# The output projection of an attention block in one fp32 pass, in place of three fp32r passes

**Trace summary.** How to read it: one execution, slowest core, us unless ns; L and a number is a source line. 1 busy time by engine, 2 the same in 40 slices (tenths; PEclk the granted TensorE clock), 3 DMA queues, 4 the chain that set the end, 5 groups by cost and what they waited for, 6 DMA issues and landing times. The chain is left out here.

```text
span 285.5 us, 4777 instructions; the slowest of 8 cores (278.3 to 285.5 us)
## 1 busy us (share of the span) xinstructions
PE 245.9 (86%) x1482; PEld 215.6 (76%) x1482; DVE 240.5 (84%) x498; ACT 139.5 (49%) x242; POOL 210.3 (74%) x237
## 2 busy tenths in 40 slices
PE   7679967859788999899999999998898688789785
PEld 7663656749577987798799689877888577789774
DVE  2369998997798999899999998999986988968940
ACT  2035642354747788554757583735444542335310
POOL 7025487963997679989779998789799898653641
PEclk9689997797999999999999999999999999979957
DMA  6993000020002000000300000100100000000010
GB/s 139 294 329 136 0 1 0 2 73 2 0 2 73 1 0 2 0 5 0 110 3 0 1 2 0 39 0 1 41 0 37 2 0 0 34 7 37 2 54 19
DMA packets 3488, 10.36 MB, mean 36 GB/s; under 512 B 644, under 2 KB 900, under 8 KB 3208
## 3 DMA queue, kind: packets, MB, share of 16 engines
q1 hardware_dynamic: 3464, 10.06, 11.1%
HBM read 7.96 MB, written 2.10 MB: 35 GB/s over the span
## 5 line engine op out<-in xcount | busy, mean ns | idle before, releaser
L1292 PE MATMUL bank<-wgu_hi,tailT_hi 128*128 128x352 f32 x128 | 43.0, 336 | 5.4 <-issue 3.4
L1292 PE MATMUL bank<-wgu_lo,tailT_hi 128*128 128x352 f32 x128 | 41.6, 325 | 0.0
L1292 PE MATMUL bank<-wgu_hi,tailT_lo 128*128 128x352 f32 x128 | 41.5, 324 | 0.0
L1292 PEld LDWEIGHTS bank<-wgu_hi,tailT_hi 128*128 128x128 f32 x128 | 24.3, 190 | 8.1 <-issue 4.8
L668 POOL TENSOR_TENSOR hq_v<-hh,hq_r 128x704 f32<-128x704 f32 (+1 forms) x17 | 23.7, 1391 | 8.2 <-DVE hq_r L1245 8.2
L677 POOL TENSOR_TENSOR hq<-hq_t,hq_ds 128x704 f32<-128x704 f32 (+1 forms) x17 | 22.7, 1335 | 8.6 <-DVE hq_t L1259 8.6
L537 POOL TENSOR_TENSOR rstd<-ve,half_neg 128x2 f32<-128x2 f32 (+1 forms) x20 | 17.9, 895 | 12.8 <-DVE ve L922 12.3
L879 ACT ACTIVATE sg<-bank 128x352 f32<-128x352 f32 x32 | 14.8, 464 | 22.7 <-PE bank L1292 22.5
L870 ACT ACTIVATE tailT_hi<-bank 128x512 fp32r<-128x512 f32 (+1 forms) x18 | 9.9, 549 | 31.9 <-PE bank L1532 25.0
L1292 PEld LDWEIGHTS bank<-wgu_lo,tailT_hi 128*128 128x128 f32 x128 | 24.2, 189 | 0.0
L1292 PEld LDWEIGHTS bank<-wgu_hi,tailT_lo 128*128 128x128 f32 x128 | 24.2, 189 | 0.0
(11 more groups left out here) (208 smaller groups left out, 846.7 us busy)
## 6 DMA issues: line engine op xcount, KB each, us to landing
x_in<-in_x SPq DMA_DIRECT2D x4, 512.0 KB, 4.0
out<-y_out SPq DMA_DIRECT2D x7, 256.0 KB, 2.1
gu_x<-in_gate_up_raw SPq DMA_DIRECT2D x2, 512.0 KB, 9.0
qk_w<-in_qk_pack SPq DMA_DIRECT2D x1, 1024.0 KB, 10.7
m_rest<-in_mod_rest SPq DMA_DIRECT2D x1, 1024.0 KB, 14.7
v_w<-in_v_pack SPq DMA_DIRECT2D x1, 768.0 KB, 16.3
dn_x<-in_down_raw SPq DMA_DIRECT2D x1, 704.0 KB, 18.4
m_first<-in_mod_first SPq DMA_DIRECT2D x1, 512.0 KB, 7.9
```

Source lines behind the costliest of these rows:

```text
L1292: last = pe.matmul(out_, a, w, start=n == 0, stop=n == len(pairs) - 1)
```

**Timings so far.**

| what | value |
|---|---|
| time, median of three runs | 286.16 us |
| profiled execution, slowest core (0) | 285.5 us span |
| the other cores of that execution | 278.3 to 282.5 us |
| PE (TensorE matmul) busy | 245.9 us, 86% |
| DVE (VectorE) busy | 240.5 us, 84% |
| POOL (GpSimd) busy | 210.3 us, 74% |
| ACT (ScalarE) busy | 139.5 us, 49% |
| granted TensorE clock, core 0 | 0.946 of full speed |

**Task.**

```python
def _forward(x, Wq, bq, Wk, bk, Wv, bv, Wq2, bq2, Wk2, bk2, Wv2, bv2, Wo, bo, gamma, beta):
    q = x @ Wq + bq; k = x @ Wk + bk; v = x @ Wv + bv
    q = _split_heads(q @ Wq2 + bq2)      # 16 heads of 16
    k = _split_heads(k @ Wk2 + bk2)
    v = _split_heads(v @ Wv2 + bv2)
    q = jax.nn.elu(q) + 1.0
    k = jax.nn.elu(k) + 1.0
    S = jnp.einsum('bhld,bhle->bhde', k, q)
    out = jnp.einsum('bhmd,bhde->bhme', v, S)
    qks = jnp.einsum('bhld,bhld->bhl', q, k) + EPS_QK
    out = out / qks[..., None]
    out = out.transpose(0, 2, 1, 3).reshape(B, L, D_MODEL)
    out = out @ Wo + bo
    y = x + out
    return layernorm(y) * gamma + beta

# x is (32, 512, 256)
h = _layernorm(x) * (1 + ca) + sa
x = x + ga * _forward(h, ...)
h = _layernorm(x) * (1 + cb) + sb
x = x + gb * ffn(h)          # fp4_linear gate and up (704), silu, fp4_linear down
```

**Modification.** Wo is loaded straight into one fp32 tile, and the projection multiplies `oT_f` with it, two matmuls for each token tile instead of six. The tasks that made `wo_hi`, `wo_lo`, `oT_hi` and `oT_lo` are gone from the lists of ScalarE, VectorE and GpSimd, with their semaphores; the order of the remaining tasks and TensorE's list are as they were. VectorE may overwrite `oT_f` once the projection of the batch before has read it.

```diff
-        wo = [sb(f"wo_{n}", [P, KC, D], F32R) for n in ("hi", "lo")]
+        wo = sb("wo", [P, KC, D])
...
-        wo_in = tmp("wo_in", [P, KC, D])
...
-        oT = [sb(f"oT_{n}", [P, KC, L], F32R) for n in ("hi", "lo")]
...
-            for done, value in (("rows_lo_ready", 1), ("bvT_ready", KC), ("wo_lo_ready", 1), ("wvT_ready", 1)):
+            for done, value in (("rows_lo_ready", 1), ("bvT_ready", KC), ("wvT_ready", 1)):
...
-            fetch("wo", wo_in[:], wo_raw)
+            fetch("wo", wo[:], wo_raw)
...
-            def set_wo(*_):
-
-                pool.wait_ge(U["wo_hi_ready"], 1)
-                pool.tensor_tensor(wo[1][:], wo_in[:], wo[0][:].bitcast(F32),
-                                   ALU.subtract).then_inc(U["wo_lo_ready"], 1)
...
-            def set_wo(*_):
-
-                act.wait_ge(loaded["wo"], 16)
-                act.activation(wo[0][:], wo_in[:], ACT.Copy).then_inc(U["wo_hi_ready"], 1)
...
-            def attend(b, n):
-
-                reached(act, "o_ready", b, KC, n)
-                reached(act, "y_mm", b, T, T - 1, T)
-                act.activation(oT[0][:, n], oT_f[:, n], ACT.Copy).then_inc(S["o_hi_ready"], 1)
...
-                reached(dve, "o_lo_ready", b, KC, n, KC)
+                reached(dve, "y_mm", b, T, T - 1, T)
                 dve.scalar_tensor_tensor(oT_f[:, n], tr_bank[n][:], bvs[:, n:n + 1], rT[:, n], ALU.add,
                                          ALU.mult).then_inc(S["o_ready"], 1)
-
-            def attend_low(b, n):
-
-                reached(dve, "o_hi_ready", b, KC, n)
-                dve.tensor_tensor(oT[1][:, n], oT_f[:, n], oT[0][:, n].bitcast(F32),
-                                  ALU.subtract).then_inc(S["o_lo_ready"], 1)
...
-                        pe.wait_ge(U["wo_lo_ready"], 1)
+                        pe.wait_ge(loaded["wo"], 16)
                     reached(pe, "bvs_ready", b, 1, 0)
                     reached(pe, "wvs_lo_ready", b, 1, 0)
-                    reached(pe, "o_hi_ready", b, KC, KC - 1)
-                    reached(pe, "o_lo_ready", b, KC, KC - 1)
+                    reached(pe, "o_ready", b, KC, KC - 1)
...
-                pairs = []
                 for n in range(KC):
-                    pairs += three(oT, wo, (slice(None), n, tile), (slice(None), n))
-                for n, (a, w) in enumerate(pairs):
-                    last = pe.matmul(y, a, w, start=False, stop=n == len(pairs) - 1)
+                    last = pe.matmul(y, oT_f[:, n, tile], wo[:, n], start=False, stop=n == KC - 1)
                 last.then_inc(S["y_mm"], 1)
```

More of the change, by code:

```diff
@@ L40 @@
     "gpsimd": """
[L41 to L59, removed]
+        w_fit:0:0 stats:0:0 w_fit:0:1 w_fit:0:2 set_rows project_qk:0:0 project_qk:0:1 w_fit:0:3 project_qk:0:2
@@ new lines @@
+        project_qk:0:3 w_fill:0:0 w_fill:0:1 shift:0:0 shift:0:1 shift:0:2 shift:0:3 w_fill:0:2 w_fill:0:3 stats:1:0
+        y_stats:0:0 y_norm:0:0 y_stats:0:1 x1_stats:0:0 y_norm:0:1 project_qk:1:0 project_qk:1:1 modulate:0:0
+        project_qk:1:2 project_qk:1:3 modulate:0:1 x_fit:0:0 shift:1:0 shift:1:1 shift:1:2 x_fill:0:0 shift:1:3
+        x_fit:0:1 x1_stats:0:1 x_fill:0:1 modulate:0:2 modulate:0:3 stats:2:0 h_fit:0:0.- y_stats:1:0 x_fit:0:2
+        x_fit:0:3 y_stats:1:1 h_fill:0:0.- y_norm:1:0 h_fit:0:1.- x_fill:0:2 y_norm:1:1 project_qk:2:0 project_qk:2:1
@@ new lines @@
+        x1_stats:1:0 h_fill:0:1.- x_fill:0:3 project_qk:2:2 project_qk:2:3 modulate:1:0 modulate:1:1 h_fit:0:2.-
+        shift:2:0 shift:2:1 shift:2:2 x_fit:1:1 h_fill:0:2.- residual:0:0 h_fit:0:3.- x_fill:1:1 shift:2:3 residual:0:1
+        x1_stats:1:1 h_fill:0:3.- modulate:1:2 modulate:1:3 stats:3:0 h_fit:1:0.- x_fit:1:3 y_stats:2:0 y_stats:2:1
+        y_norm:2:0 h_fill:1:0.- y_norm:2:1 h_fit:1:1.- x_fill:1:3 x1_stats:2:0 project_qk:3:0 project_qk:3:1
+        h_fill:1:1.- modulate:2:0 modulate:2:1 x1_stats:2:1 project_qk:3:2 project_qk:3:3 residual:0:2 h_fit:1:2.-
@@ new lines @@
+        x_fit:2:1 residual:0:3 h_fill:1:2.- shift:3:0 h_fit:1:3.- x_fill:2:1 modulate:2:2 modulate:2:3 h_fill:1:3.-
+        shift:3:1 shift:3:2 shift:3:3 residual:1:0 x_fit:2:3 residual:1:1 h_fit:2:0.- x_fill:2:3 y_stats:3:0
+        h_fill:2:0.- y_norm:3:0 h_fit:2:1.- residual:1:2 x1_stats:3:0 y_stats:3:1 residual:1:3 h_fill:2:1.- modulate:3:0
+        modulate:3:1 h_fit:2:2.- x_fit:3:1 y_norm:3:1 h_fill:2:2.- x_fill:3:1 x1_stats:3:1 h_fit:2:3.- modulate:3:2
+        modulate:3:3 h_fill:2:3.- x_fit:3:3 residual:2:0 h_fit:3:0.- x_fill:3:3 residual:2:1 h_fill:3:0.- residual:2:2
@@ L60 @@
+        h_fit:3:1.- residual:2:3 h_fill:3:1.- h_fit:3:2.- h_fill:3:2.- h_fit:3:3.0 h_fit:3:3.1 residual:3:0 residual:3:1
+        h_fill:3:3.0 h_fill:3:3.1 residual:3:2 residual:3:3""",
     "scalar": """
         set_c w_size:0:0 set_qk norm:0:0 norm:0:1 norm:0:2 norm:0:3 turn_h:0:0 set_rows w_size:0:1 project_qk:0:0
-        set_wo w_size:0:2 project_qk:0:1 project_qk:0:2 project_qk:0:3 split_rows w_size:0:3 set_v spread_g:0:0
-        spread_r:0:0 fold_v:0:0 turn_r:0:0 attend:0:0 attend:0:1 w_turn:0:0 w_turn:0:1 spread_ln:0:0 norm:1:0
@@ L64 @@
[L64 to L68, removed]
@@ L69 @@
-        gate_up:0:1.1 y_norm:1:1 turn_hidden:0:0 project_qk:2:0 project_qk:2:1 h_size:0:1.- turn_tail:0.0:0.2
-        project_qk:2:2 project_qk:2:3 gate_up:0:2.0 gate_up:0:2.1 modulate:1:0 modulate:1:1 turn_hidden:0:1
-        turn_tail:0.1:0.3 spread_r:2:0 spread_g:2:0 gate_up:0:3.0 h_size:0:2.- gate_up:0:3.1 fold_v:2:0
-        x_size:1:1 turn_r:2:0 turn_hidden:0:2 h_size:0:3.- keep_late:0:0 turn_tail:0.2:1.0 keep:1:0 gate_up:1:0.0
-        attend:2:0 attend:2:1 modulate:1:2 modulate:1:3 gate_up:1:0.1 turn_hidden:0:3 spread_ln:2:0 norm:3:0
@@ L74 @@
[L74 to L82, removed]
+        w_size:0:2 project_qk:0:1 project_qk:0:2 project_qk:0:3 split_rows w_size:0:3 set_v spread_g:0:0 spread_r:0:0
@@ new lines @@
+        fold_v:0:0 turn_r:0:0 w_turn:0:0 w_turn:0:1 spread_ln:0:0 norm:1:0 norm:1:1 norm:1:2 norm:1:3 y_norm:0:0
+        turn_h:1:0 w_turn:0:2 y_norm:0:1 modulate:0:0 w_turn:0:3 project_qk:1:0 project_qk:1:1 modulate:0:1
+        project_qk:1:2 project_qk:1:3 w_turn:0:4 spread_g:1:0 x_size:0:0 spread_r:1:0 fold_v:1:0 turn_r:1:0
+        turn_tail:-:0.0 x_size:0:1 modulate:0:2 gate_up:0:0.0 w_turn:0:5 turn_tail:-:0.1 modulate:0:3 gate_up:0:0.1
+        keep:0:0 norm:2:0 norm:2:1 norm:2:2 norm:2:3 spread_ln:1:0 h_size:0:0.- x_size:0:2 y_norm:1:0 gate_up:0:1.0
@@ new lines @@
+        turn_h:2:0 x_size:0:3 gate_up:0:1.1 y_norm:1:1 turn_hidden:0:0 project_qk:2:0 project_qk:2:1 h_size:0:1.-
+        turn_tail:0.0:0.2 project_qk:2:2 project_qk:2:3 gate_up:0:2.0 gate_up:0:2.1 modulate:1:0 modulate:1:1
+        turn_hidden:0:1 turn_tail:0.1:0.3 spread_r:2:0 spread_g:2:0 gate_up:0:3.0 h_size:0:2.- gate_up:0:3.1 fold_v:2:0
+        x_size:1:1 turn_r:2:0 turn_hidden:0:2 h_size:0:3.- keep_late:0:0 turn_tail:0.2:1.0 keep:1:0 gate_up:1:0.0
+        modulate:1:2 modulate:1:3 gate_up:1:0.1 turn_hidden:0:3 spread_ln:2:0 norm:3:0 norm:3:1 norm:3:2 norm:3:3
@@ new lines @@
+        turn_tail:0.3:1.1 h_size:1:0.- turn_h:3:0 y_norm:2:0 gate_up:1:1.0 x_size:1:3 gate_up:1:1.1 y_norm:2:1
+        project_qk:3:0 project_qk:3:1 turn_hidden:1:0 h_size:1:1.- project_qk:3:2 turn_tail:1.0:1.2 project_qk:3:3
+        modulate:2:0 modulate:2:1 gate_up:1:2.0 turn_hidden:1:1 gate_up:1:2.1 turn_tail:1.1:1.3 spread_g:3:0
+        gate_up:1:3.0 h_size:1:2.- gate_up:1:3.1 spread_r:3:0 modulate:2:2 fold_v:3:0 x_size:2:1 turn_r:3:0
+        turn_hidden:1:2 modulate:2:3 h_size:1:3.- turn_tail:1.2:2.0 gate_up:2:0.0 turn_hidden:1:3 gate_up:2:0.1
@@ L83 @@
+        keep_late:1:0 turn_tail:1.3:2.1 x_size:2:3 h_size:2:0.- keep:2:0 gate_up:2:1.0 gate_up:2:1.1 y_norm:3:0
+        turn_hidden:2:0 turn_tail:2.0:2.2 h_size:2:1.- spread_ln:3:0 modulate:3:0 gate_up:2:2.0 y_norm:3:1 gate_up:2:2.1
+        modulate:3:1 turn_hidden:2:1 turn_tail:2.1:2.3 keep_late:2:0 h_size:2:2.- x_size:3:1 gate_up:2:3.0 gate_up:2:3.1
         turn_tail:2.2:3.0 turn_hidden:2:2 modulate:3:2 modulate:3:3 h_size:2:3.- gate_up:3:0.0 gate_up:3:0.1
         turn_tail:2.3:3.1 x_size:3:3 gate_up:3:1.0 h_size:3:0.- gate_up:3:1.1 turn_hidden:2:3 turn_tail:3.0:3.2
-        turn_hidden:3:0 h_size:3:1.- gate_up:3:2.0 gate_up:3:2.1 keep:3:0 turn_tail:3.1:3.3 turn_hidden:3:1
@@ L86 @@
-        h_size:3:2.- gate_up:3:3.0 gate_up:3:3.1 turn_tail:3.2:- h_size:3:3.0 h_size:3:3.1 turn_hidden:3:2
-        keep_late:3:0 turn_tail:3.3:- turn_hidden:3:3""",
+        turn_hidden:3:0 h_size:3:1.- gate_up:3:2.0 gate_up:3:2.1 keep:3:0 turn_tail:3.1:3.3 turn_hidden:3:1 h_size:3:2.-
+        gate_up:3:3.0 gate_up:3:3.1 turn_tail:3.2:- h_size:3:3.0 h_size:3:3.1 turn_hidden:3:2 keep_late:3:0
+        turn_tail:3.3:- turn_hidden:3:3""",
     "vector": """
-        set_c w_max:0:0 w_scale:0:0 set_sa w_invert:0:0 stats:0:0 w_step:0:0 set_qk stats_means:0:0
@@ L90 @@
[L90 to L109, removed]
@@ L110 @@
```

(82 more changed lines are left out.)

**Outcome.** Run time went down by 1.6%.

The changed kernel takes 281.42 us (four runs, 280.55 to 282.58), against 286.22 us before (285.98 to 286.32). The ratio is 0.984, with a 95% interval of 0.981 to 0.988. In some executions on these chips the cores of one die ran at a clearly lower clock; such executions, and such cores in a profile, are left out of all numbers here.

The account below looks back on a forecast made before the run. The prediction took TensorE and VectorE together as the bound from 140 to 200 us (57.58 and 57.01 of 60 us busy). It summed 286.2 - 3.2 - 1.1 - 2 + 1.6 = 281.5 us, range 277.5 to 284.8.

Parts of the forecast that it names:

- The wait of 3.2 us in the first batch: Ahead of batch 0's output projection: TensorE's 3.21 us wait for VectorE's oT_lo goes, on the path, gaining 3.2 us.
- The lower granted clock behind the idle time: TensorE, 61 to 66 us, right behind the idle time: granted clock 0.78 recovers, gaining 1.1 us.
- VectorE's relief in the later batches: After the first batch: VectorE's relief is about 6 us; with TensorE full itself, a third counts, gaining 2 us.
- The fp32 products: Output projection: two fp32 products take 0.86 us against 0.76 for six passes, costing 1.6 us over sixteen tiles.
- The slower way: Whole kernel: fixed orders eat the early gain, VectorE's relief is worthless, longer projection and collisions remain: 288 us; chance of slower 0.07.

**Why the prediction was right, and where its sum was not.**

The main cause of the 4.8 us is one wait, with the lower clock behind it. In the first batch TensorE stood still ahead of the output projection, for 3.2 us on the slowest core and 1.3 to 3.2 us on the others, until VectorE had made the low part of the attention output (GpSimd's work held VectorE up there, see the last section); all later TensorE work is queued behind it. With the high and low parts put back in the first batch alone, that wait returned (3.16 us), batch 1 started 5.0 us later than in the changed kernel, the last matmul came 3.6 us later (standard error 0.6), and the kernel took 284.8 us, a single time, beside 285.2 to 285.7 us for the kernel before on the same chip; the changed kernel took 281.4 us. That run puts the work of ScalarE and VectorE back together with the wait; but from the end of the wait to batch 1 TensorE has no gap on core 0, so these 5.0 us are the wait and the lower clock. With the splitting of Wo put back as well, the kernel was as slow as before (ratio 1.004, interval 0.9995 to 1.009).

The whole gain at the last matmul is 4.2 us (standard error 0.9). The forecast was 281.5 us and the time is 281.42, but the total is closer than its terms.

- **The wait of 3.2 us in the first batch goes, and it lies on the path.** Right. The projection follows the step ahead of it without a gap, and with the low part put back in that batch alone everything behind the wait moves. The sum counted its worth in full to the end; with the clock it moved batch 1 by 5.0 us, of which 3.6 were left at the last matmul.
- **The lower granted clock behind the idle time comes back, 1.1 us.** The mechanism was right, the size too small. With the wait put back, TensorE ran its first projection, right behind 3.16 us of idling, at a mean granted clock of 0.72 over 6 us, so partly at the lower of its two levels, 1.2 GHz. That is 0.28 x 6 = 1.7 us, and batch 1 starts 5.0 - 3.2 = 1.8 us later than the wait alone explains. In the changed kernel the same projection has 1.00. The forecast took the stretch from 61 to 66 us of the kernel before, which was cut too short: from 63 to 69 us it reads 0.72 too, the same 1.7 us.
- **VectorE's relief in the later batches, counted with a third, 2 us.** Wrong. With the high and low parts put back in batches 1 to 3, the kernel took 278.1 and 280.5 us, no more than the changed kernel, though VectorE did all that work again. A busy share of 95% was read as a limit. Before the change, from 100 to 200 us, the list of TensorE's waits comes to only 4.1 us, and it puts 0.2 us of them down to VectorE:

```profile
PE bank L1561 <- POOL hq L677: 1.9, 4, 0.7
PE bank L1292 <- issue: 1.5, 3, 1.1
PE bank L1524 <- issue: 0.5, 2, 0.2
PE bank L1580 <- DVE f_o L1273: 0.2, 1, 0.2
```

(Columns: who waited for whom, us in total, times, longest us.) This was there to be read beforehand, as a hint and not as proof: "issue" names no cause, and in the kernel with the wait put back it stood in the place of VectorE's low part. In the kernel before, TensorE waited for `oT_lo` once, in the first batch.

- **The fp32 products cost 0.10 us more per tile, 1.6 us in all.** The direction was right; the rows now show 0.14 us per tile and 2.2 us in all. With three fp32r passes in place of the fp32 products and no splitting, the products of a tile took 0.77 us in place of 0.91 and the last matmul came 1.3 us earlier (standard error 0.6). The Trainium skill, "FP8 and Floating Point Precision", section "TensorE Precision Notes", counts four passes through the array for true fp32. By that rule two fp32 products are eight passes against six; the trace agrees with the direction and shows less, 0.91 us against 0.77.
- **The splitting of Wo was not counted.** It was left out of the sum. GpSimd's subtraction (2.3 us) stood ahead of its other set-up work, and without it TensorE's first product of the q and k features (f_qk) comes 3.1 us earlier. Put back alone, the splitting delayed batch 1 by 2.5 us, but only 0.9 us (standard error 0.7) were left at the last matmul, and the kernel took 281.8 and 282.1 us. So leaving it out of the sum did little harm.
- **The slower way, 288 us through fixed orders that eat the early gain.** It did not come. Some of it is there: the lead is 6.15 us at the start of batch 1 and 4.2 us at the last matmul. The longer products are part of that. Where the rest of Wo's early lead is given back was not isolated.

So the total was met in part by luck. The relief was counted with 2 us and is worth nothing; against it, the clock was counted 0.6 us too low and Wo, 0.9 us, not at all, and not all of the early gain reached the end. Added up run by run at the last matmul, 3.6 for the first batch, 0.9 for Wo and 1.3 against for the products make 3.2 us, where the change has 4.2; the difference is within the errors of 0.6 to 0.9 us that each of these numbers has.
